# Attention scores on 32-row tiles of TensorE with a compact K, and reordered engine programs

## What was changed

Both score passes take a head's 32 rows of `qa` and `ka` alone and put them on the array's rows of the same number (`tile_position`). `ka` keeps K in the layout of Q; it is loaded by one DMA of each half rather than four, and no zeros are written into it. Its former space stays allocated, as the experts use it later. In an iteration the steps stand in another order on each engine. The last iterations (16 to 19) are one straight list of steps on PE, ACT and DVE, with the shared expert's steps, now split in an `up` and a `down` part, between the others.

```diff
-        ka = [sb(f"ka{i}", [P, G, HG, S], BF16) for i in range(2)]
+        ka_space = [sb(f"ka{i}", [P, HG, G, S], BF16) for i in range(2)]
+        ka = [space[:, 0, :, :] for space in ka_space]
...
-                    for j in range(HG):
-                        sp.dma_start(ka[par][ROWS * j:ROWS * (j + 1), at, j, :], dk[par].rearrange("(g j) r t -> j r g t", g=G)[j][:, at, :]).then_inc(s_ld[half], 16)
+                    sp.dma_start(ka[par][:, at, :], dk[par].rearrange("(g j) r t -> (j r) g t", g=G)[:, at, :]).then_inc(s_ld[half], 16)
...
-                    for i in range(2):
-                        nc.gpsimd.memset(ka[i][:, :, :, :], 0.0).then_inc(s["ka_zero"], 1)
...
 def first(i, par, u, q):
+                    rows = slice(ROWS * (j + q), ROWS * (j + q + 1))
                     for t in range(QT):
-                        last = nc.tensor.matmul(ps_s1[QT * u + q][:, t, :], qa[par][:, g, t * P:(t + 1) * P], ka[par][:, g, j + q, :], start=True, stop=True)
+                        last = nc.tensor.matmul(ps_s1[QT * u + q][:, t, :], qa[par][rows, g, t * P:(t + 1) * P], ka[par][rows, g, :],
+                                                start=True, stop=True, tile_position=(rows.start, 0))
...
 def second(i, par, u, a):
+                    rows = slice(ROWS * j, ROWS * (j + 1))
                     for q in range(QT):
-                        last = nc.tensor.matmul(ps_st[a][:, q * S:(q + 1) * S], ka[bp][:, g, j, q * P:(q + 1) * P], qa[bp][:, g, :], start=True, stop=True)
+                        last = nc.tensor.matmul(ps_st[a][:, q * S:(q + 1) * S], ka[bp][rows, g, q * P:(q + 1) * P], qa[bp][rows, g, :],
+                                                start=True, stop=True, tile_position=(rows.start, 0))
```

The list of PE's steps in the last iterations begins and ends so:

```diff
+                def drain():
+
+                    rows_in(12, 0)
+                    second(16, 0, 0, 0)
+                    values(16, 0, 0)
...
+                    shared_up(0)
+                    second(16, 0, 7, 0)
+                    second(16, 0, 7, 1)
+                    values(16, 0, 6)
+                    heads_mixed(14)
+                    shared_up(1)
...
+                    shared_down(12)
+                    shared_up(14)
+                    shared_down(13)
+                    shared_up(15)
```

More of the change, by code:

```diff
@@ L267, in pv_at, with run @@
             return b, (u // 2 - 1) % G if u % 2 == 0 else None, lag
-        def run(eng, iteration, before=None):
+        def run(eng, iteration, before=None, end=LAST):
             for i in range(FIRST, 6):
@@ L277, in run @@
                 iteration(i + 1, 1)
-            for i in range(LOOPED, LAST):
+            for i in range(LOOPED, end):
                 if before and i in before:
@@ L281, in run @@
                 iteration(i, i % 2)
-        shared_at = [(B + 1, u) for u in range(1, UNITS)] + [(B + 2, u) for u in (1, 3, 5)] + [(B + 3, u) for u in (0, 2, 3)]
-        def shared_here(i, u):
-            return [shared_at.index((i, u))] if isinstance(i, int) and (i, u) in shared_at else []
         experts_programs = experts_phase(nc, sb, sem, locals())
@@ L477, in iteration @@
                         layer_norm_in(0, par)
+                    if has(i, -3):
+                        layer_norm_in(i + 3, 1 - par)
                     if has(i, 3):
@@ L608, in iteration @@
                     exps(i, 0, 0)
+                    values(i, 0)
                     exps(i, 0, 1)
-                    values(i, 0)
-                    for n in shared_here(i, 0):
-                        shared(n)
                     if has(i, 1):
@@ L617, in iteration @@
                     exps(i, 1, 1)
+                    if has(i, 0):
+                        values_out(i, par)
                     if has(i, -1):
@@ L621, in iteration @@
                         log_variance(i - 3)
-                    for n in shared_here(i, 1):
-                        shared(n)
                     exps(i, 2, 0)
                     exps(i, 2, 1)
-                    if has(i, 0):
-                        values_out(i, par)
                     values(i, 2)
-                    for n in shared_here(i, 2):
-                        shared(n)
                     exps(i, 3, 0)
                     exps(i, 3, 1)
+                    exps(i, 4, 0)
+                    if has(i, -2):
+                        tokens_out(i + 2, par)
                     if has(i, 3):
                         guess(i - 3)
-                    for n in shared_here(i, 3):
-                        shared(n)
                     if has(i, 2):
                         heads_out(i - 2)
-                    if has(i, -2):
-                        tokens_out(i + 2, par)
-                    exps(i, 4, 0)
                     exps(i, 4, 1)
+                    values(i, 4)
                     if has(i, 0):
                         maxima(i, 0)
-                    values(i, 4)
-                    for n in shared_here(i, 4):
-                        shared(n)
                     exps(i, 5, 0)
                     exps(i, 5, 1)
-                    for n in shared_here(i, 5):
-                        shared(n)
                     if has(i, -2):
@@ L669, in iteration @@
                         rows_out(i - 3)
[L670 to L675, removed]
+                def drain():
+                    exps(16, 0, 0)
+                    exps(16, 0, 1)
+                    exps(16, 1, 0)
+                    log_variance(13)
+                    exps(16, 1, 1)
+                    values(16, 0)
+                    exps(16, 2, 0)
+                    maxima(15, 1)
+                    guess(13)
+                    exps(16, 2, 1)
+                    values(16, 2)
+                    exps(16, 3, 0)
+                    exps(16, 3, 1)
+                    values(16, 4)
+                    heads_out(14)
+                    exps(16, 4, 0)
+                    exps(16, 4, 1)
+                    exps(16, 5, 0)
+                    exps(16, 5, 1)
+                    exps(16, 6, 0)
+                    exps(16, 6, 1)
+                    rows_out(13)
+                    exps(16, 7, 0)
+                    exps(16, 7, 1)
+                    values(16, 6)
+                    silu(0)
+                    values(17, 0)
+                    silu(1)
+                    silu(2)
+                    heads_out(15)
+                    silu(3)
+                    rows_out(14)
+                    silu(4)
+                    silu(5)
+                    silu(6)
+                    silu(7)
+                    silu(8)
+                    silu(9)
+                    rows_out(15)
+                    silu(10)
+                    silu(11)
+                    silu(12)
+                    silu(13)
+                    silu(14)
+                    silu(15)
+                run(act, iteration, {0: biases}, B)
+                drain()
                 routed()
@@ L857, in iteration @@
                     second(i, par, 0, 1)
+                    values(i, par, 0)
+                    if has(i, 4):
+                        gates(i - 4)
                     first(i, par, 0, 1)
-                    values(i, par, 0)
                     if has(i, 1):
                         maxima(i - 1, 1 - par, 1)
-                    for n in shared_here(i, 0):
-                        shared(n)
+                    second(i, par, 1, 0)
                     first(i, par, 1, 0)
-                    second(i, par, 1, 0)
+                    second(i, par, 1, 1)
@@ L867, in iteration @@
+                    if has(i, 0):
+                        values_in(i, par)
                     first(i, par, 1, 1)
[L868 to L872, removed]
+                    first(i, par, 2, 0)
                     if has(i, -1):
                         variances(i + 1)
-                    first(i, par, 2, 0)
-                    first(i, par, 2, 1)
@@ L878, in iteration @@
                     second(i, par, 2, 0)
                     second(i, par, 2, 1)
-                    if has(i, 0):
-                        values_in(i, par)
+                    values(i, par, 2)
+                    first(i, par, 2, 1)
+                    second(i, par, 3, 0)
                     if has(i, 2):
                         heads_out(i - 2, 1)
-                    values(i, par, 2)
-                    for n in shared_here(i, 2):
-                        shared(n)
+                    second(i, par, 3, 1)
@@ L888, in iteration @@
                     first(i, par, 3, 0)
-                    second(i, par, 3, 0)
                     first(i, par, 3, 1)
-                    second(i, par, 3, 1)
-                    for n in shared_here(i, 3):
-                        shared(n)
+                    first(i, par, 4, 0)
+                    second(i, par, 4, 0)
+                    if has(i, -2):
+                        tokens_in(i + 2)
                     if has(i, 2):
                         heads_in(i - 2)
-                    if has(i, -2):
```

(259 more changed lines are left out.)

58 lines of the change are left out of this document (20 added, 38 removed).

## The computation

```python
h = layernorm(x)
q, k, v = heads(h @ Wq.T), heads(h @ Wk.T), heads(h @ Wv.T)
q_c, k_c = q - mean(q), k - mean(k)                  # over the 8 dimensions of a head
cov = q_c @ k_c.T / 8
var = outer(var(q), var(k)) / 8
x = x + merge(softmax(cov + var) @ v) @ Wo.T

t = layernorm(x)                                     # 4096 tokens
w, idx = top2(softmax(t @ Wg)); w = w / (sum(w) + 1e-9)
y = sum over the 2 chosen experts of w * (silu(t @ W1 + b1) @ W2 + b2)
out = x + y + 0.1 * (silu(t @ Ws1 + bs1) @ Ws2 + bs2)
```

## The kernel as it stood

| what | value |
|---|---|
| time, median of 3 runs | 528.57 us (527.28 to 528.70) |
| the profiled execution's own time | 528.25 us |
| its span in the profile | 526.3 us |
| TensorE (PE) busy | 467.1 us, 89% |
| VectorE (DVE) busy | 364.3 us, 69% |
| ScalarE (ACT) busy | 321.4 us, 61% |
| GpSimd (POOL) busy | 255.1 us, 48% |
| first score pass (L721), second (L734) | 512 matmuls each |
| `ka` loads from DRAM | 128 of 32 KB |

### One profiled run, no edit

One profiled execution on the slowest core, in us unless ns is written; L12 is line 12 of the kernel. 1 busy time (PEld: TensorE's weight loads), 2 busy tenths in 40 slices (PEclk: granted clock), 3 DMA queues, 4 the chain that ended last, 5 costly groups with the idle time before them and its releaser, 6 DMA issues.

```text
span 526.3 us, 14554 instructions
## 1 busy us (share of the span) xinstructions
PE 467.1 (89%) x4469; PEld 372.0 (71%) x4469; DVE 364.3 (69%) x1048; ACT 321.4 (61%) x775; POOL 255.1 (48%) x446
## 2 busy tenths in 40 slices
PE   3689998999999999999999889788999999999900
PEld 2245675777776777777776479688999999999800
DVE  4487887888888888888887345447755555555337
ACT  3137787887888778887888644333444444444534
POOL 5533122665446554465544561633266666666620
PEclk9998999999999999999999979999999999999955
DMA  7233452342222322222410080002122222222057
GB/s 231 75 96 113 139 161 69 87 131 81 72 72 71 94 70 74 61 83 77 113 56 16 25 336 2 23 21 67 47 75 81 74 72 80 70 84 63 31 205 274
DMA packets 55265, 48.32 MB, mean 92 GB/s; under 512 B 9000, under 2 KB 49747, under 8 KB 55212
## 3 DMA queue, kind: packets, MB, share of 16 engines
q1 hardware_dynamic: 50668, 39.23, 24.9%
q0 software_dynamic: 4544, 8.44, 4.6%
HBM read 25.24 MB, written 23.04 MB: 92 GB/s over the span
## 4 chain that ended last, share of the span: by engine, by line
PE 67%; issue 10%; POOL 6%; DMA 5%; DVE 4%; SPq 4%; ACT 3%; POOLq 1%; DVEq 0%; ACTq 0%
PE ps L1335 14%; PE ps L721 10%; PE ps L748 10%; PE ps L734 8%; PE ps L1325 3%; PE ps L1324 3%; PE ps L1326 3%; DMA ka<-dk 2%; PE ps L759 2%; PE ps L792 2%; POOL xrows L465 2%; PE ps L1314 2%; PE ps L776 2%; PE ps L793 1%; POOL orows L1558 1%
## 5 line engine op out<-in xcount | busy, mean ns | idle before, releaser
L1114 DVE TENSOR_REDUCE negmax<-ps 128x2 f32<-128x512 f32 x256 | 170.1, 686 | 24.2 <-PE ps L721 22.4
L550 ACT ACTIVATE probs<-ps 128x512 f32<-128x512 f32 x256 | 138.2, 593 | 19.4 <-PE ps L734 17.0
L721 PE MATMUL ps<-ka,qa 128*128 128x256 bf16 x512 | 94.6, 280 | 8.4 <-ACT records L517 3.6
L734 PE MATMUL ps<-qa,ka 128*128 128x256 bf16 x512 | 87.9, 274 | 0.9 <-ACT probs L550 0.7
L465 POOL DMA_INDIRECT xrows<-xrow,slot x64 | 64.1, 1002 | 26.5 <-issue 26.5
L721 PEld LDWEIGHTS ps<-ka,qa 128*128 128x128 bf16 x512 | 43.9, 99 | 39.8 <-DVE negmax L1114 16.0
L748 PE MATMUL ps<-probs,vx 128*32 128x256 f32 x1024 | 68.5, 385 | 0.0
L1558 POOL DMA_INDIRECT orows<-vx,probs x40 | 42.3, 1058 | 39.5 <-DVE vx L1496 29.0
L734 PEld LDWEIGHTS ps<-qa,ka 128*128 128x128 bf16 x512 | 48.1, 98 | 9.6 <-ACT probs L550 2.1
L1558 POOL DMA_INDIRECT orows<-vx,ka x38 | 40.1, 1055 | 21.6 <-DVE vx L1496 13.9
L450 POOL COPY w1f<-x2nT 128x256 f32<-128x256 f32 (+1 forms) x16 | 6.6, 415 | 81.5 <-ACT x2nT L605 81.5
(11 more groups left out here) (209 smaller groups left out, 1104.6 us busy)
## 6 DMA issues: line engine op xcount, KB each, us to landing
xrows<-pad_row SPq DMA_DIRECT2D x8, 516.0 KB, 4.6
qa<-dq SPq DMA_DIRECT2D x32, 128.0 KB, 2.1
ka<-dk SPq DMA_DIRECT2D x128, 32.0 KB, 1.9
probs<-xrows SPq DMA_DIRECT2D x20, 129.0 KB, 2.1
ka<-xrows SPq DMA_DIRECT2D x19, 129.0 KB, 2.1
dq<-qk_parts SPq DMA_DIRECT2D x16, 128.0 KB
dk<-qk_parts SPq DMA_DIRECT2D x16, 128.0 KB
w1f<-L_ffn_W SPq DMA_DIRECT2D x8, 256.0 KB, 3.1
```

The costliest lines, as they stand in the source:

```text
L550: nc.scalar.activation(probs[g % 2][:, 2 * (u % 2) + a, :, :].rearrange("p q t -> p (q t)"), ps_st[a], ACT.Exp).then_inc(s["exp_r"], 1)
L721: last = nc.tensor.matmul(ps_s1[QT * u + q][:, t, :], qa[par][:, g, t * P:(t + 1) * P], ka[par][:, g, j + q, :], start=True, stop=True)
L734: last = nc.tensor.matmul(ps_st[a][:, q * S:(q + 1) * S], ka[bp][:, g, j, q * P:(q + 1) * P], qa[bp][:, g, :], start=True, stop=True)
L1114: nc.vector.tensor_reduce(negmax[par][:, :, 2 * u + q], ps_s1[QT * u + q], AX.X, ALU.max, negate=True).then_inc(s["max_r"], 1)
```

## Timing with the edit

Run time went down by 2.7%.

| | before | after |
|---|---|---|
| time, median | 528.12 us (527.28 to 528.70) | 513.84 us (513.65 to 518.80) |
| ratio | | 0.9734, 95% interval 0.9696 to 0.9772 |
| span of the profiled execution | 526.3 us | 512.1 us |
| last first-pass matmul | 285.3 us | 281.3 us |
| last second-pass matmul | 298.1 us | 296.7 us |

The change made the kernel 2.7% faster, and the forecast time of 514.5 us was met. The trace splits the 14.2 us by which the two spans differ: 4.0 us are won up to the last first-pass matmul, 10.3 us between it and the first routed tile (79.4 us before, 69.1 us after), and none behind it.

A forecast was written before the change was run, and what follows sets the result against it. The prediction took PE to bound the loop, busy for 50 of 50 us. It summed 7 us for the loop, 6 for the drain and 1 for the start to 14 us, so 514.5 us, range 496 to 532.

The forecast's parts named there:

- idle time and low clock: In the drain, PE idles 2.6 and 3.4 us at clocks 0.83 and 0.89; the straight order should win about 6 us.
- 7 us for the loop: In the loop, overlap less changes of array mode leaves 0.5 us per iteration, some 7 us in 14 iterations.
- 1 for the start: At the start, dropping the zeros and having fewer loads wins perhaps 1 us.
- 1.7 had been counted: Score passes, per iteration: 16 passes following another quarter's each hide at most one 0.108 us matmul, 1.7 us.
- 1.2 had been put for the changes of mode: Per iteration, six more round trips between score matmuls' row tiles and other steps cost 1.2 us.
- The forecast's rival: Row-tile mode changes cost 0.4 us, not 0.2: about 1.5 us lost per iteration, some 542 us; slower overall had chance 0.16.
- eleven round trips: Changes into and out of row tiles per iteration, by which the forecast priced its slower case's loss of about 1.5 us.
- 16 places in the new order: In an iteration, places where one score pass follows another of a different quarter, each hiding at most one 0.108 us matmul.

## Review

### Why the forecast was right in sum, and where its terms were off

The main cause of the 14 us is the straight order of the last iterations: with that list alone in the old kernel the time fell by 2.0% (519.2 us, some 10.5 us), and the whole change took 10.3 us less from the last first-pass matmul to the first routed tile. In that stretch PE's idle time went from 10.9 to 3.2 us, and by estimate a clock of 0.94 had cost it 4.8 us (0.06 x 79.4) and one of 0.98 then 1.4 us (0.02 x 69.1); 7.7 and 3.4 us make 11.1, near the 10.3 measured. The forecast named both, idle time and low clock, but put them at 6 us from two windows that show 5.9 us of idle time; the term was mis-sized, since PE also idled outside those windows and the clock came on top. Moving the late transposition of batch 14's rows alone, in the old kernel, won 0.55%, so that late step alone does not hold these iterations back. PE has all shared tiles to do before the first routed one, and they now begin 12.7 us behind the last first pass, between the last second passes, rather than 19.2 us. That this earlier start is what counts is argued: no run moved it without the rest of the list.

The forecast of 514.5 us came within 0.7 us of the measured 513.84 by luck. Its terms were 7 us for the loop, 6 for the last iterations and 1 for the start; 4.0, 10.3 and 0 were measured.

The loop was forecast to win 0.5 us per iteration, 7 us in all. The period, the mean distance between the first score matmuls of successive batches (6 to 14), fell by 0.65 us, from 16.58 to 15.93, but the last first pass came only 4.0 us earlier. Batch by batch, these distances show 3.4 us lost in two early iterations, the first (1.1 us) and the fourth (2.3 us), and 7.3 us won in the others together. The first was slow: its two projections took 2.01 us (from 35.38 us), where those of before took 0.94 us and later ones of after 0.97 us. The fourth ran in part at half clock (6.8 us of it, from 82.7 us), from about the time when PE waited 2.14 us for a load of `ka`; in the timeline of after:

```profile
82.93 0.60 PE L743 MATMUL ps<-ka,qa 32*128 32x256 bf16 x2 [2.14 <-DMA ka<-dk]
```

Before waited 2.34 us for the same load and stayed at full clock, so the wait alone does not explain the fall, and its cause stays open:

```profile
82.06 0.61 PE L721 MATMUL ps<-ka,qa 128*128 128x256 bf16 x4 [2.34 <-DMA ka<-dk]
```

Of the loop's sum, overlap won against changes of the array's mode, each side was too small, and the two errors nearly cancelled. Adding up, over batches 6 to 13, the time from each matmul's start to the next one's, the score passes fell from 7.47 to 5.30 us per iteration, 2.2 us where 1.7 had been counted: two passes on different quarters of the array's rows can run side by side with both their matmuls, where the forecast let each neighbour hide one. All other steps rose from 9.11 to 10.63 us, 1.5 us where 1.2 had been put for the changes of mode; 0.3 us of this is PE waiting for DVE's residual sum before it transposes the rows. A change of mode lies in either sum, by the step that it follows, so what overlap and changes of mode are worth by themselves is not shown.

The forecast's rival, a change of mode so dear (0.4 us a round trip) that the loop gets slower, did not come about. It had also been priced with eleven round trips, where the forecast itself counted six more than before: six make a loss of 0.7 us per iteration, and eleven one of 1.7, not 1.5.

What the forecast left out is the condition under which any of the loop's gain is won. Row tiles (score matmuls on 32 rows, with the compact `ka`) alone in the old kernel gave 0.9996 of its time. The score passes got shorter, and PE's chain then went twice per iteration through ScalarE's 0.6 us copy of the transposed score maxima, for which the gates and the projections wait because they use its PSUM bank: 5.9 us of waiting over nine iterations, where before had 0.2. The whole change also gives the maxima of the two halves of the heads each other's bank. With row tiles, the straight list and the old order of the loop, that swap alone brought the period from 16.66 to 16.02 us. The whole change with the row tiles taken out stayed at 16.72 us, and at 0.9843 of the old time rather than 0.9734. So in the loop it is row tiles and the swapped banks together that win. The forecast counted 16 places in the new order where a pass follows one on another quarter; that order was not what mattered, as the old one is within 0.09 us of it. The Trainium skill (TensorEngine Tiling (Array Packing), PSUM Bottleneck) warns that with a faster TensorE the PSUM copy may become the bottleneck; the 0.58 and 0.60 us copies on the chain of the kernel with row tiles alone agree.

The single microsecond for the start was not won: the first score matmul starts at 27.4 us in both kernels, so the zeros and the four loads were not on the path there.

### What to carry to other kernels

When a change shortens the engine that is busy throughout, list first what each of its steps waits for and how much of that the work removed was covering; here a shared PSUM bank took back the whole gain of row tiles, and a swap of two banks gave it. At the end of a pipeline, look for independent work that could start inside the waits of the last iterations: here moving one late step passed the wait on, while a whole list that also begins that work earlier filled the engine. A total that comes out right is no proof of its terms; kernels with parts of the change left out showed which of them add and which need each other.

### What the runs showed of the hardware

Matmuls on different quarters of the rows start together. In the loop of after, a first pass on quarter 1 and a second pass on quarter 2 run side by side, both matmuls of each:

```profile
195.47 0.28 PE L743 MATMUL ps<-ka,qa 32*128 32x256 bf16 x1
195.47 0.28 PE L758 MATMUL ps<-qa,ka 32*128 32x256 bf16 x1
195.59 0.27 PE L743 MATMUL ps<-ka,qa 32*128 32x256 bf16 x1
195.59 0.27 PE L758 MATMUL ps<-qa,ka 32*128 32x256 bf16 x1
```

They also overtake: at 187.50 us in the timeline further up, four second-pass matmuls start within 0.13 us, and the first of the first pass 0.10 us behind them, though the program has unit 7's steps as second (quarter 2), first (quarter 2), second (quarter 3), first (quarter 3). These starts fit each quarter keeping its own order only. The Trainium skill (TensorE: Matmul & The Clock Gate, The mechanism) says that matmuls start strictly in program order; here the measurement decides.

Full-array steps between row tiles take longer: the values' projection, four float32 matmuls, held PE for 0.447 us before and 0.644 us after, from its first start to the next step's, and for 0.447 us in the whole change with the row tiles taken out.
